# Splitting sorted positions into digits on ScalarE by rounding, without VectorE

### What is the reference?

```python
pe = softmax(posembed @ pos_w + pos_b)
y = _moe_mlp(hidden, sg_w, su_w, sd_w)
for i in range(16):
    gate_feature = hidden * pe[i] @ gate_w + gate_b       # 1808 tokens x 192
    gate_weight, gate_idx = top_k(gate_feature, 96)
    gate_weight = softmax(gate_weight)
    gathered = take_along_axis(hidden, gate_idx, axis=-1)
    y = y + _moe_mlp(gathered * gate_weight, eg_w[i], eu_w[i], ed_w[i])
```

### What was edited?

VectorE no longer takes the low digit with a bitwise AND. ScalarE adds a large number to the positions and writes bfloat16 (`rounded`), so that the rounding leaves a multiple of 16, and takes the number away again; that is the high part. GpSimd then subtracts the high part from the whole position for the low digit, where it subtracted the low digit for the high part. The work of ScalarE is released by the last search of a block. The last block is still split by VectorE, with the same four instructions.

```diff
+STEP16 = 3072.0
-        digits = sb("digits", [TILE, COLS], U16)
+        rounded = sb("rounded", [TILE, COLS], BF16)
-                LAST_STEP = 2 * (2 * ROUNDS - 1) + 1
+                LAST_STEP = 2 * (2 * ROUNDS - 1)
                 def close_block(n):
-                    many, par = experts_of(n), n % 2
-                    last = 1 if many > 2 else 0
-                    dve.wait_ge(chains[last], LAST_STEP)
-                    if n:
-                        dve.wait_ge(plain, n)
-                    src = idx[:, par, 0:many].rearrange("p e r -> p (e r)")
-                    nc.vector.tensor_scalar(digits[:, 0:many * TOP], src, LO - 1, None, ALU.bitwise_and).then_inc(ranked, 1)
+                    close_pair(1 if experts_of(n) > 2 else 0)
                     if n == LAST:
+                        src = idx[:, n % 2].rearrange("p e r -> p (e r)")
+                        digits = idx[:, 1 - n % 2].rearrange("p e r -> p (e r)")
                         dve.wait_ge(ranked, n + 1)
                         dve.wait_ge(digits_out, 16 * n)
-                        nc.vector.tensor_scalar(dcode[:, 1, 1, :], digits[:], 1.0, None, ALU.mult).then_inc(parted_last, 1)
+                        nc.vector.tensor_scalar(digits, src, LO - 1, None, ALU.bitwise_and).then_inc(parted_last, 1)
                         dve.wait_ge(parted_last, 1)
+                        nc.vector.tensor_scalar(dcode[:, 1, 1, :], digits, 1.0, None, ALU.mult).then_inc(parted_last, 1)
...
-                    dve.sem_clear(chains[last])
                 def slot(t, g):
...
-                        found.then_inc(chain, 1)
-                        done += 1
+                        if pair == many // 2 - 1:
+                            found.then_inc(ranked, 1)
                 def prepare(n):
...
-                    nc.scalar.activation(dcode[:, 1, 1, 0:w], digits[:, 0:w], ACT.Copy)
-                    nc.scalar.activation(whole[:, 0:w], idx[:, par, 0:many].rearrange("p e r -> p (e r)"), ACT.Copy).then_inc(plain, 1)
+                    src = idx[:, par, 0:many].rearrange("p e r -> p (e r)")
+                    nc.scalar.activation(rounded[:, 0:w], src, ACT.Copy, bias=STEP16 - LO / 2 + 0.5).then_inc(near, 1)
+                    nc.scalar.activation(whole[:, 0:w], src, ACT.Copy)
+                    act.wait_ge(near, n + 1)
+                    nc.scalar.activation(dcode[:, 0, 1, 0:w], rounded[:, 0:w], ACT.Copy, bias=-STEP16).then_inc(plain, 1)
                 def square(n):
-                    nc.gpsimd.tensor_tensor(dcode[:, 0, 1, w], whole[:, w], dcode[:, 1, 1, w], ALU.subtract).then_inc(parted, 1)
+                    nc.gpsimd.tensor_tensor(dcode[:, 1, 1, w], whole[:, w], dcode[:, 0, 1, w], ALU.subtract).then_inc(parted, 1)
```

More of the change, by code:

```diff
@@ L383, in build @@
         plain, ranked, coded, digits_out, rows_in = sem("plain"), sem("ranked"), sem("coded"), sem("digits_out"), sem("rows_in")
-        negated, parted, parted_last = sem("negated"), sem("parted"), sem("parted_last")
+        near, negated, parted, parted_last = sem("near"), sem("negated"), sem("parted"), sem("parted_last")
         rows_last = [sem(f"rows_last_{x}") for x in range(OCT // QUADS)]
@@ L626, in close_block @@
                 def close_block(n):
-                    many, par = experts_of(n), n % 2
-                    last = 1 if many > 2 else 0
-                    dve.wait_ge(chains[last], LAST_STEP)
-                    if n:
-                        dve.wait_ge(plain, n)
-                    src = idx[:, par, 0:many].rearrange("p e r -> p (e r)")
-                    nc.vector.tensor_scalar(digits[:, 0:many * TOP], src, LO - 1, None, ALU.bitwise_and).then_inc(ranked, 1)
+                    close_pair(1 if experts_of(n) > 2 else 0)
                     if n == LAST:
+                        src = idx[:, n % 2].rearrange("p e r -> p (e r)")
+                        digits = idx[:, 1 - n % 2].rearrange("p e r -> p (e r)")
                         dve.wait_ge(ranked, n + 1)
                         dve.wait_ge(digits_out, 16 * n)
-                        nc.vector.tensor_scalar(dcode[:, 1, 1, :], digits[:], 1.0, None, ALU.mult).then_inc(parted_last, 1)
+                        nc.vector.tensor_scalar(digits, src, LO - 1, None, ALU.bitwise_and).then_inc(parted_last, 1)
                         dve.wait_ge(parted_last, 1)
+                        nc.vector.tensor_scalar(dcode[:, 1, 1, :], digits, 1.0, None, ALU.mult).then_inc(parted_last, 1)
+                        dve.wait_ge(parted_last, 2)
                         nc.vector.tensor_tensor(dcode[:, 0, 1, :], src, dcode[:, 1, 1, :], ALU.subtract).then_inc(parted_last, 1)
-                        dve.wait_ge(parted_last, 2)
+                        dve.wait_ge(parted_last, 3)
                         nc.vector.tensor_tensor(dcode[:, :, 0, :], dcode[:, :, 1, :], dcode[:, :, 1, :], ALU.mult).then_inc(coded, 1)
-                    dve.sem_clear(chains[last])
                 def slot(t, g):
```

### What did one profiled run look like?

One profiled execution on the slowest core, in us unless ns is written; L12 is line 12 of the kernel. 1 busy time (PEld: TensorE's weight loads), 2 busy tenths in 40 slices (PEclk: granted clock), 3 DMA queues, 4 the chain that ended last, 5 costly groups with the idle time before them and its releaser, 6 DMA issues.

```text
span 2598.7 us, 48229 instructions
## 1 busy us (share of the span) xinstructions
PE 2292.9 (88%) x11466; PEld 1248.8 (48%) x11466; DVE 2503.0 (96%) x13317; ACT 1701.1 (65%) x4088; POOL 1790.0 (69%) x2163
## 2 busy tenths in 40 slices
PE   7788989899999889889888998888889988889888
PEld 4555445455454454444544444444445444344344
DVE  5897999999999999999999999999999999999994
ACT  4355676766676667677766767667576676666664
POOL 1245777777686777777777777767677677676674
PEclk7688899989899899999899899899997998978789
DMA  4021122222221222222222222222222122222221
GB/s 109 16 57 28 47 56 61 46 50 55 52 56 50 48 58 46 57 48 53 54 53 54 52 52 51 49 59 47 58 46 54 45 55 52 53 47 53 45 51 34
DMA packets 124863, 133.58 MB, mean 51 GB/s; under 512 B 40019, under 2 KB 112734, under 8 KB 124582
## 3 DMA queue, kind: packets, MB, share of 16 engines
q1 hardware_dynamic: 123270, 128.02, 21.1%
q0 software_dynamic: 880, 1.62, 0.2%
q10 hardware_dynamic: 432, 0.86, 0.1%
HBM read 102.58 MB, written 27.87 MB: 50 GB/s over the span
## 4 chain that ended last, share of the span: by engine, by line
DVE 82%; PE 10%; ACT 2%; DMA 2%; issue 2%; POOL 1%; SPq 0%; DVEq 0%; ACTq 0%; POOLq 0%
DVE idx L665 29%; DVE keys L667 28%; DVE vals L661 24%; PE ps L1306 2%; PE ps L1387 1%; DMA rows<-digit_d 1%; DVE digits L634 1%; PE ps L1363 1%; DVE nmax L603 1%; DMA digit_d<-dcode 1%; PE ps L1294 1%; PE ps L1319 1%; PE ps L1360 1%; PE ps L1268 1%; DMA looked_s<-in_mask_in 1%
## 5 line engine op out<-in xcount | busy, mean ns | idle before, releaser
L1136 POOL TENSOR_TENSOR picked<-looked_s,code 128x384 f32<-128x384 f32 (+1 forms) x896 | 879.4, 990 | 459.5 <-ACT looked_s L862 458.1
L665 DVE FIND_INDEX8 idx<-vals,keys 128x8 uint16<-128x192 f32 x2712 | 944.2, 349 | 0.0
L862 ACT ACTIVATE looked_s<-ps 128x384 f32<-128x384 f32 (+1 forms) x896 | 440.3, 491 | 658.6 <-PE ps L1306 656.0
L667 DVE MATCH_REPLACE8 keys<-vals,keys 128x192 f32<-128x192 f32 x2486 | 844.0, 339 | 0.0
L1306 PE MATMUL ps<-code,table 128*128 128x384 f32 (+1 forms) x1824 | 843.5, 546 | 0.0
L661 DVE MAX8 vals<-keys 128x8 f32<-128x192 f32 x2712 | 822.7, 343 | 17.7 <-ACT keys L811 17.7
L852 ACT ACTIVATE code<-ps 128x768 f32<-128x768 f32 (+1 forms) x896 | 725.5, 810 | 66.0 <-PE ps L1294 52.2
L1294 PE MATMUL ps<-rows,codew 17*128 17x384 bf16 (+1 forms) x1824 | 320.9, 348 | 177.8 <-ACT code L852 110.2
L1294 PEld LDWEIGHTS ps<-rows,codew 17*128 17x128 bf16 x1824 | 86.9, 92 | 737.2 <-ACT code L852 371.4
L1306 PEld LDWEIGHTS ps<-code,table 128*128 128x128 f32 x1824 | 317.4, 206 | 188.9 <-issue 152.4
L1363 PE MATMUL ps<-xwt,wexp 96*96 96x128 f32 x1792 | 271.8, 299 | 34.9 <-ACT xwt L818 32.7
(11 more groups left out here) (170 smaller groups left out, 2235.6 us busy)
## 6 DMA issues: line engine op xcount, KB each, us to landing
wexp<-in_w_exp SPq DMA_DIRECT2D x58, 576.0 KB, 4.3
wdown<-in_w_down SPq DMA_DIRECT2D x58, 576.0 KB, 4.5
digit_d<-dcode SPq DMA_DIRECT2D x56, 384.0 KB, 2.6
rows<-digit_d SPq DMA_DIRECT2D x220, 96.0 KB
table<-norm_d SPq DMA_DIRECT2D x448, 3.0 KB
patch<-in_patches SPq DMA_DIRECT2D x16, 108.0 KB, 4.8
norm_d<-hs SPq DMA_DIRECT2D x16, 84.8 KB
tok_d<-h SPq DMA_DIRECT2D x16, 84.8 KB
```

The costliest lines, as they stand in the source:

```text
L665: found = nc.vector.max_index(idx[:, par, e, at], vals[:, par, e, at], from_keys[:, e, :])
L667: nc.vector.match_replace(from_keys[:, e, :], vals[:, par, e, at], from_keys[:, e, :], NEG).then_inc(chain, 1)
L862: nc.scalar.activation(looked_s[:, o % 4, 0:w], ps[:, LOOK_B[o % 2], 0:w], ACT.Copy).then_inc(looked_out, 1)
L1136: nc.gpsimd.tensor_tensor(picked[:, o % PICKS, w], looked_s[:, o % 4, w], code[:, o % 4, 1, w], ALU.mult).then_inc(picked_ready, 1)
```

### How fast was the old version?

| what | us |
|---|---|
| median of 3 runs | 2601.3 (2597.6 to 2602.01) |
| profiled execution | 2600.56, span 2598.7 |
| VectorE (DVE) busy | 2503.0 (96%) |
| TensorE (PE) busy | 2292.9 (88%), granted clock 0.901 |
| GpSimd (POOL) busy | 1790.0 (69%) |
| ScalarE (ACT) busy | 1701.1 (65%) |
| share of VectorE in the chain that ended last | 82% |

### Faster or slower?

The edit saved 0.65% of the run time.

The changed kernel takes 2584.36 us (median of 6 runs, 2578.11 to 2589.78) against 2600.75 us of the kernel before in the same runs: 16.4 us less, ratio 0.9935 with a 95% interval of 0.9923 to 0.9947. A second set of runs gave 2583.19 against 2601.88 us, ratio 0.9932 (0.9908 to 0.9956). It is faster, and it lies inside the range; of the 27 us that were summed, 16 to 19 arrived.

What follows compares the result with a forecast made beforehand. The prediction took VectorE, busy for all 600 us from 700 to 1300 us, as the bound; 2601 - 27 = 2574 us, taken as 2575 us for small new waits, with 2567 to 2590 us in 8 of 10 cases.

Steps and rivals of the forecast that it cites:

- VectorE sets the pace: From 700 to 1300 us VectorE is busy all 600 us, TensorE 541, ScalarE 413; VectorE stays the bound.
- The digit costs its row less 0.08 us of overlap: On VectorE, every block but the last: 56 x (0.563 - 0.08) makes 27 us that its queue loses.
- The tail is unchanged: After the search: the last block keeps the digit instruction and its chain, so no time is added or saved.
- ScalarE's added 29 us fall into idle time: One added ScalarE instruction per block, about 0.52 us, some 29 us in all; ScalarE has 187 of 600 us idle.
- the earlier release gives slack: A block's last search releases digit work; ScalarE waited 66.0 us before, so slack behind the search exceeds 27 us.
- 1 us is enough for small new waits: Allowance for the whole kernel: the summed 2574 us was taken as 2575 us.
- The way to the other side: Look-up side paces about half the blocks; added 29 us delays keys; about 2607 us; slower by over 0.2%: chance 0.03.

### Why was the prediction right in its direction and nearly in its size, and where it was off?

The kernel takes 2584 us; forecast were 2575 us, with 2567 to 2590 us as the range.

- **VectorE sets the pace, so its queue's time is the kernel's time.** Right, and the main cause of the measured gain: with the instruction that takes the low digit on VectorE put back alone into the changed kernel, that took 2610.97 us against 2583.19 us, 27.8 us more (the instruction cost 30.3 us there by the distances to the next start, for GpSimd's subtraction then stood in its way more often). In the traces of before and after the search instructions follow each other at the same distances, and the 25.7 us behind the digit instructions are gone.
- **The digit costs its row less 0.08 us of overlap, 27 us in all.** Right to 1.3 us. The prediction did not say why a 0.16 us instruction costs 0.47 us on average; the trace shows it held while GpSimd works, up to 2.6 us at a time.
- **The tail is unchanged, because the last block keeps its instructions.** This step failed. The tail from the last MAX8 grew from 64.7 us to 69.1 and 69.5 us in two profiles. The same four instructions that split the last block's positions on VectorE stand there, but TensorE's last look-up before the last block's digits came back from HBM (the last rows) started 5.3 us behind the last MAX8 instead of 8.8. One of the four met a row of GpSimd instructions and took 3.6 to 3.8 us, TensorE stood 6.12 us for the last rows, and came back at a mean granted clock of 0.78 instead of 1.00. With ScalarE's work released late again, as in the kernel before, the tail was 65.7 us; with the next tile's keys made two steps earlier it was 69.2 us under the early release and 63.3 us under the late one, in one profile each. By these five profiles the earlier release lengthened the tail; but one more ScalarE copy per block gave 63.4 us under the early release, so how near the look-up side comes to the search depends on more than the release.
- **ScalarE's added 29 us fall into idle time, the earlier release gives slack, and 1 us is enough for small new waits.** The term for new waits was mis-sized. The search waited 4.4 and 3.4 us behind block 1, in two profiles, for its keys (the gate features that it sorts), 0.3 us before. A further ScalarE copy per block made the changed kernel 5.9 us slower in the median, with intervals that overlap, so that work is probably not free, and making the next tile's first keys two steps earlier took 6.2 us off the median, to 2577.03 us, and both stalls out of the trace. Idle totals (66 us of ScalarE waiting for the search) had been taken as slack for all of the kernel. What counts is the slack of the keys in the one block in four that begins a new tile: where the changed kernel stalled first it had been 2.84 us, and by then the search had gained 5.3 us and the keys 0.5, counted from the first MAX8.
- **The way to the other side: the look-up side already paces half of the blocks, and the added ScalarE work makes the keys late.** The search did wait for keys, but 4 us or so of the 26, not all of them. In the kernel before ScalarE waited for the digits in only 27 of 56 blocks, so it was the later one in the others, but that did not hold VectorE: behind block 1 the search waited for keys once, for 0.22 us. And that the added work is what made the keys late is not shown: counted from the first MAX8 they came 0.5 and 3.6 us sooner than before at the two stalls of the first profile, and 2.5 us later at the one stall of the second.

So VectorE gained the 26 us in full, and about 8.5 us of that was lost again: 4.1 as waits for keys and 4.4 in the tail, in the profiled pair. The time fell inside the range because these two losses, of which the sum had 1 us, were small beside the gain.

What stays open is how the 4 us of waits divide between a search that comes sooner and added ScalarE work without which the keys might have come sooner too. A variant with only two ScalarE copies was not tried. Nor is it shown why the medians with the late release (2580.52 us) and with late release and early keys both (2580.23 us) are no better than with early keys alone (2577.03 us): their intervals overlap, and in the one profile of both together VectorE spent 4 us more on the reductions of the attention's scores and the waits for them.

### What carries over to other kernels?

On an engine that never idles, price an instruction by the distance to the next start and look at all of its occurrences: a short one that others can hold costs far more than its quiet case. Then look for the smallest slack of each input that the faster engine will ask for, block by block, and not for the total of idle time. A changed release moves the phase of all that hangs on it, and the place where that shows is the tail, where nothing hides a held instruction or a clock that fell.

### What did the runs show of the hardware?

- A 128x384 uint16 instruction of VectorE cost 0.16 us where nothing held it and up to 2.6 us where GpSimd was at work; the six dearest of 55, 1.3 us and more, each lasted through two or three GpSimd instructions in a row, and not through one only. A 128x768 one of two inputs in SBUF took 0.56 to 3.83 us in the same place of the tail over eight profiles.
- The rows' lengths on VectorE grew by 4 to 5 ns each (MAX8 343 to 348, the search for positions 349 to 354) with the starts as far apart as before. Over more than 10,000 rows this looks like 54 us more work and is none. It does not come from the change either: a second profile of the changed kernel gave 357 ns for MAX8, and that with early keys 343.
- ScalarE's copy of 128x384 uint16 to bfloat16 takes 0.53 us with a number added and 0.52 us without; with a bfloat16 source and a number taken away it takes 0.52 us.
